# Leaving out TensorE's filler matmuls behind the scores of the last unit, in an eight-core graph-network kernel

**Profile.** How to read it: one execution, slowest core, us unless ns; L and a number is a source line. 1 busy time by engine, 2 the same in 40 slices (tenths; PEclk the granted TensorE clock), 3 DMA queues, 4 the chain that set the end, 5 groups by cost and what they waited for, 6 DMA issues and landing times.

```text
span 535.2 us, 15990 instructions; the slowest of 8 cores (532.6 to 535.2 us)
## 1 busy us (share of the span) xinstructions
PE 521.1 (97%) x5160; PEld 483.8 (90%) x5160; DVE 465.7 (87%) x1268; ACT 476.2 (89%) x1765; POOL 298.4 (56%) x482
## 2 busy tenths in 40 slices
PE   8999999999999999999999999999999999999993
PEld 8989989999999999999999999999999999998772
DVE  3576898989989999989999899898989889899986
ACT  4666899998899999999998999998899799999893
POOL 0035637574565576665655655667565528577652
PEclk9999999999999999999999999999999999999997
DMA  7985012220211210102101010001100111000001
GB/s 194 229 255 135 2 33 76 76 61 3 61 47 31 59 33 21 34 29 61 32 31 32 18 31 18 32 32 32 31 18 16 33 32 33 16 19 15 19 32 61
DMA packets 19266, 27.06 MB, mean 51 GB/s; under 512 B 3504, under 2 KB 18736, under 8 KB 19184
## 3 DMA queue, kind: packets, MB, share of 16 engines
q1 hardware_dynamic: 19184, 26.03, 17.4%
HBM read 19.44 MB, written 6.29 MB: 48 GB/s over the span
## 4 chain that ended last, share of the span: by engine, by line
PE 86%; DMA 5%; ACT 5%; issue 1%; DVE 1%; SPq 1%; POOL 1%; POOLq 0%; ACTq 0%; DVEq 0%
PE W L601 12%; PE W L602 12%; PE W L603 12%; PE W L764 7%; PE W L592 5%; PE W L594 5%; PE W L593 5%; PE S L682 5%; PE W L778 4%; PE W L703 4%; PE W L754 4%; PE S L689 4%; DMA xT<-in_xT 3%; ACT L L909 2%; PE W L721 2%; PE W L788 2%
## 5 line engine op out<-in xcount | busy, mean ns | idle before, releaser
L909 ACT ACTIVATE L<-W,mG 128x128 f32<-128x128 f32 x384 | 141.3, 418 | 2.7 <-DVE mG L1089 2.1
L1185 POOL TENSOR_TENSOR pT<-pT,rT 128x384 f32<-128x384 f32 x64 | 53.6, 855 | 99.6 <-DVE rT L1007 99.5
L909 ACT ACTIVATION_READ_ACCUMULATOR L<-W,mG 128x1 f32 x384 | 98.0, 259 | 0.0
L1080 DVE COPY_PREDICATED_SCALAR W<-nota,masked 128x512 f32 x96 | 70.9, 744 | 11.0 <-ACT W L898 10.5
L1201 POOL TENSOR_TENSOR hw<-th,rows 128x768 f32<-128x768 f32 x32 | 59.1, 1845 | 37.7 <-ACT th L893 37.0
L860 ACT ACTIVATE pT<-S,mT 128x128 f32<-128x128 f32 x192 | 69.5, 404 | 1.0 <-DVE mT L1000 0.8
L1089 DVE TENSOR_REDUCE mG<-W 128x4 f32<-128x512 f32 x96 | 65.1, 681 | 1.1
L917 ACT ACTIVATE ptG<-W 128x512 f32<-128x512 f32 x96 | 59.6, 638 | 5.5 <-PE W L764 5.2
L898 ACT ACTIVATE W<-W 128x512 f32<-128x512 f32 x96 | 57.2, 619 | 1.1 <-PE W L754 0.8
L764 PE MATMUL W<-ident,L 128*128 128x128 f32 x384 | 57.1, 274 | 0.8 <-ACT L L909 0.5
L1000 DVE CUSTOM_DVE_ANT_0 S<-S,nota 128x128 f32<-128x128 f32 x192 | 49.9, 316 | 1.7 <-PE S L682 1.6
(11 more groups left out here) (167 smaller groups left out, 1877.7 us busy)
## 6 DMA issues: line engine op xcount, KB each, us to landing
x<-in_x SPq DMA_DIRECT2D x16, 192.0 KB, 3.5
mid<-tail SPq DMA_DIRECT2D x16, 192.0 KB, 2.4
x<-mid SPq DMA_DIRECT2D x16, 192.0 KB, 2.6
out<-tail SPq DMA_DIRECT2D x16, 192.0 KB, 2.0
xT<-in_xT SPq DMA_DIRECT2D x13, 192.0 KB, 3.5
ws<-in_L_gnn_Wq SPq DMA_DIRECT2D x6, 192.0 KB, 5.6
ws<-in_L_gnn_Wk SPq DMA_DIRECT2D x6, 192.0 KB, 6.2
ws<-in_L_gnn_Wv SPq DMA_DIRECT2D x6, 192.0 KB, 7.0
```

What stands on the lines that cost most here:

```text
L909: done = av(L[:, v % NL, a, :], bank[f"logits{t}", v][:, i * 128:(i + 1) * 128], ACT.Exp, bias=mG[:, v % NG, a:a + 1], accum_out=lG[:, v % ...
L1080: vec.copy_predicated(four(bank[f"logits{t}", v][:, :]), nota[:, v % GRAPHS, :].unsqueeze(1).to_broadcast([128, GB, 128]), masked[:, :].un ...
```

**Starting point.**

| what | value |
| --- | --- |
| median of 3 runs | 537.19 us (536.55 to 537.85) |
| the profiled execution | 537.1 us, span 535.2 us on the slowest core |
| spans of the 8 cores | 532.6 to 535.2 us |
| TensorE (PE) busy | 521.1 us, 97% of the span |
| ScalarE (ACT) busy | 476.2 us, 89% |
| VectorE (DVE) busy | 465.7 us, 87% |
| GpSimd (POOL) busy | 298.4 us, 56% |
| chain that ended last | PE 86%, DMA 5%, ACT 5% |
| mean granted TensorE clock of the 8 cores | 0.994 to 0.997 |

**Reference program.**

```python
# attention (L0, L2): 6 heads of 64, mask from adj
q, k, v = heads(x @ Wq + bq), heads(x @ Wk + bk), heads(x @ Wv + bv)
probs = softmax(q @ k.T / sqrt(64) + where(adj, 0, NEG))
att = (probs @ v) @ Wf + bf
# graph attention (L1, L3): 12 heads of 32
h = einsum('bnd,ade->bane', x, W); th = tanh(h)
a = th @ w_src + swap(th @ w_dst)
a = softmax(where(adj, leaky_relu(a, 0.2), -999))
o = elu(concat_heads(a @ h + b))
gate = sigmoid(x @ H_w.T + H_b)
gat = gate * o + (1 - gate) * x
# per layer
x = layernorm(x + layer(x))
```

**Modification.** The steps `warm@25` to `warm@55` are taken out of TensorE's list. The 25 fillers at the start stay, and so do all other steps, their order and their banks. The lists of the other engines are the same, and no wait of another step changes, since a filler's bank has no reader.

```diff
-h_proj@29:1 warm@25:5 context@31:5 gate_proj@29:2 y_T@30:5 out_proj@31:1 h_proj@30:5 gat_probs_T1@28:4 src_dst@29:3
+h_proj@29:1 context@31:5 gate_proj@29:2 y_T@30:5 out_proj@31:1 h_proj@30:5 gat_probs_T1@28:4 src_dst@29:3
 gat_probs_T2@28:0 gate_proj@30:2 gat_probs_T0@28:3 y_T@31:0 logits0@29:5 logits1@29:1 logits2@29:2 weighted_T@28:4
-src_dst@30:0 h_proj@31:3 o_back@28:0 warm@26:4 warm@27:4 warm@28:4 logits2@30:5 logits1@30:3 warm@29:4
-gat_probs_T0@29:2 gat_probs_T2@29:4 logits0@30:2 warm@30:6 warm@31:6 warm@32:6 warm@33:6 warm@34:6 src_dst@31:1
-gat_probs_T1@29:4 warm@35:6 warm@36:6 warm@37:6 weighted_T@29:1 warm@38:4 logits0@31:4 o_back@29:0 logits1@31:3
-gate_proj@31:1 gat_probs_T1@30:5 warm@39:6 gat_probs_T0@30:2 logits2@31:1 warm@40:6 warm@41:6 gat_probs_T2@30:2
-warm@42:6 warm@43:6 warm@44:6 warm@45:6 gat_probs_T0@31:4 warm@46:6 warm@47:6 warm@48:6 warm@49:6 gat_probs_T1@31:3
-weighted_T@30:2 warm@50:5 gat_probs_T2@31:5 o_back@30:1 warm@51:0 warm@52:0 warm@53:0 weighted_T@31:5 warm@54:2
-warm@55:2 o_back@31:2
+src_dst@30:0 h_proj@31:3 o_back@28:0 logits2@30:5 logits1@30:3 gat_probs_T0@29:2 gat_probs_T2@29:4 logits0@30:2
+src_dst@31:1 gat_probs_T1@29:4 weighted_T@29:1 logits0@31:4 o_back@29:0 logits1@31:3 gate_proj@31:1 gat_probs_T1@30:5
+gat_probs_T0@30:2 logits2@31:1 gat_probs_T2@30:2 gat_probs_T0@31:4 gat_probs_T1@31:3 weighted_T@30:2 gat_probs_T2@31:5
+o_back@30:1 weighted_T@31:5 o_back@31:2
```

**After the run.** About level: a run takes 0.39% more time than it did.

Without the 31 fillers the kernel took 538.79 us (median of 9 runs, 538.6 to 539.51) against 537.19 us before: ratio 1.0039, 95% interval 1.0028 to 1.005. That is 1.6 us slower by the two medians and 2.1 us by the ratio. The profiled execution took 538.75 us; its slowest core, core 1, has a span of 536.7 us.

A forecast was written before the change was run, and what follows sets the result against it. ScalarE was taken to set the pace in the last 35 us. Half-speed groups 2.28 us, less 0.39 us fillers, less about 0.4 us hidden, plus 0.6 us earlier fall: +2.1 us, 539.3 us, between 536.5 and 542.0 us.

The forecast's parts named there:

- a fall of TensorE's clock: From 517 to 521 us, without fillers, TensorE's clock was expected to fall to half speed on at least some cores.
- A gain that it subtracted: Near the end, taking out the one filler on the chain of waits was to save 0.39 us, part of it waiting.
- most fillers cost nothing: In the last 35 us, most fillers fill time in which TensorE would wait for ScalarE anyway; removal brings little by itself.
- the groups of the last 6 us: Chain groups at half speed cost another 2.28 us; less 0.39 us of fillers and about 0.4 us hidden by ScalarE, 1.5 us.
- a fall near 508 us: An earlier fall of TensorE's clock, held possible near 508 us, for which 0.6 us was added.
- The strongest way to the other side: To the kernel's end the clock holds at 1.00: 536.8 us or a little lower; chances 0.30 same, 0.10 faster.

**Why the prediction was right on the time, and which of its steps were off.**

The prediction was 539.3 us, slower with a chance of 0.60; the measured time is 538.79 us, slower by 0.39% (ratio 1.0039, 1.0028 to 1.005). The mechanism, a fall of TensorE's clock, was right. A gain that it subtracted was not there, and it had the loss mostly in the wrong place.

In what follows, the logits are the matmuls of L754, the transposes those of the softmax's exponentials (`gat_probs_T0` to `T2`, L764), and the products those of the weights so gained with the heads (`weighted_T`, L778). The line numbers of the kernel without the fillers are lower by 3: L761 is L764 of before, L775 is L778, L785 is L788.

**The main cause is TensorE's clock.** In the profiled execution with the fillers it stays at 1.00 (2.4 GHz) from 500 us until TensorE has nothing left to do. Without them it falls to 0.50 (1.2 GHz) on all eight cores between 504 and 512 us, and on four cores (0, 2, 5 and 7) a second time behind 518 us. Real work that the kernel's end waits for then takes up to 1.8 times as long. Shown: the stretch from `logits0@30`, the logits ahead of the first gap of 1.5 us, to the last matmul takes 19.53 to 19.59 us with all fillers and 20.91 to 21.52 us without, which is 1.3 to 2.0 us more, and the kernel took 1.6 us more in its median. With 15 of the 31 fillers left, those in the three longest gaps (1.3 to 1.5 us) and in one of about 0.6 us, the kernel took 537.16 us against 537.28 us (ratio 0.9988, 0.997 to 1.0007); the stretch took 19.53 to 19.64 us on the seven cores whose clock held, and 20.70 us on the one whose clock fell. With only the other 16 left it took 539.12 us (ratio 1.0028, 1.001 to 1.0046), and the clock fell on all eight cores. The number of filler matmuls is about the same, 75 and 80: the time goes with the clock. In the first of these two kernels TensorE stood idle again at the high clock, for instance 1.00 us ahead of the last products, and nothing was lost, so idle time by itself is not the cause.

The Trainium skill, "TensorE: Matmul & The Clock Gate", section "What's actually happening", says that "the default state is throttled, and activity releases the throttle". By that rule the trace agrees: in the slow stretch TensorE was busy 1.94 and 2.00 us of two slices of 2 us, and then the clock was back.

**That most fillers cost nothing was right; that one of them cost something was not.** The prediction subtracted 0.39 us for a filler that the chain of waits shows between two real groups. In the last 9.6 us before TensorE's end, from the last transposes of unit 30 on, the kernel before had 14 fillers with 70 matmuls. Core 1 without them, whose clock had returned by then, shows the same length, 9.63 us against 9.60 us. These are the two ends of that stretch, of the slowest core in either trace; before:

```profile
516.75 0.63 PE L764 MATMUL W<-ident,L 128*128 128x128 f32 x4
...
525.80 0.55 PE L788 MATMUL W<-ident,oT 128*128 128x128 f32 x3
```

and after:

```profile
518.24 0.63 PE L761 MATMUL W<-ident,L 128*128 128x128 f32 x4 [0.56 <-ACT ptG L914]
...
527.32 0.55 PE L785 MATMUL W<-ident,oT 128*128 128x128 f32 x3 [0.60 <-ACT oT L921]
```

The filler that the chain showed stood between the products and the next transposes. These are the two groups, before:

```profile
521.10 0.86 PE L778 MATMUL W<-ptG,ha 128*32 128x128 f32 x24
521.90 0.45 PE L619 MATMUL W<-blank 128*128 128x128 bf16 x5
522.39 0.63 PE L764 MATMUL W<-ident,L 128*128 128x128 f32 x4
```

and after:

```profile
522.61 0.86 PE L775 MATMUL W<-ptG,ha 128*32 128x128 f32 x24
523.90 0.63 PE L761 MATMUL W<-ident,L 128*128 128x128 f32 x4 [0.43 <-issue]
```

With and without it the transposes start 1.29 us behind the products. In place of the filler there are 0.43 us of idle time, which the profile puts down to no other engine; what ends it stays open. So taking the filler out gained nothing, and the 0.39 us should not have been subtracted.

**The step that missed is the place of the fall.** The prediction put 1.5 us of the cost into the groups of the last 6 us, and 0.6 us into a fall near 508 us that it held for possible. It was the other way round on the core that ended last in the profile. There the fall came at 509.5 to 510 us, and the whole loss lies between 510.2 us and 518.2 us: 8.03 us from the products of unit 29 to the last transposes of unit 30, against 6.58 us before, which is 1.45 us. The last 9.6 us lost nothing. All that TensorE did at the start of that stretch ran slowly: the 24 products took 1.51 us instead of 0.86 us, and the nine matmuls of the gate projection of unit 31 (`gate_proj@31`) started 0.32 us apart instead of 0.18, so that they took 2.9 us instead of 1.6 us. The projection is the largest part. The transposes of unit 30 stand behind it in TensorE's list, and ScalarE, which had set the pace here, waited 1.0 us for them; VectorE waited 1.9 us for the projection. That the projection carries the loss is read from the traces; no run slowed it alone.

On the four cores whose clock fell again late, the loss is split. On cores 0, 2 and 7 it is 0.4 us ahead of the products of unit 29, 0.4 to 0.5 us in the stretch with the gate projection, and 0.9 to 1.0 us in the last groups; on core 5 it is 0.4, 0.9 and 0.6 us. The last of these three parts is what the prediction had described.

The spacing of these matmuls can be set beside the same page of the Trainium skill, section "Wait — 56ns, not 53.3ns?", which gives columns divided by the clock, plus 2.5 ns at the high level. As an estimate from it, 384 columns start 320 ns apart at 1.2 GHz and 162.5 ns apart at 2.4 GHz. The trace agrees on the first (0.32 us) and shows 0.17 to 0.18 us for the second, so this work slows by 1.8 times here and not by 2.

**That the sum came out so near is in part luck.** The prediction put 1.5 us late and 0.6 us early, and took off 0.39 us that was not there. Either fall alone costs about as much as both: with only fillers 25 to 37 kept the clock held until 516 us and fell late, ratio 1.0031 (1.0019 to 1.0043), and with only fillers 38 to 55 kept it fell early and held late, ratio 1.0022 (1.0013 to 1.0031). With none it is 1.0039, and the two added would give 1.0053. The traces suggest why, and do not settle it: of the five cores whose mean clock from 512 to 516 us was lowest (0.50 to 0.69) four did not fall again, and the three that were back sooner (0.80 to 0.92) all did. Why a given core falls when it does, within 4 us, was not settled; the cores run the same program on other graphs, and they differ in it in every run here.

**The strongest way to the other side, as the prediction named it, was that the clock holds because some matmul comes every two microseconds or less. It did not come to pass.** The matmuls did come so often: the longest idle time of TensorE ahead of the first fall was 1.52 us on any core. The clock fell all the same.

**What to carry to other kernels.**

In the last microseconds of a kernel, or wherever another engine sets the pace, look at the granted clock beside TensorE's busy share. Fillers in gaps in which TensorE would wait anyway cost nothing here (9.60 us with them against 9.63 us without), and leaving all 31 out cost 1.6 us of 537. Fill early and late gaps both, the longest first: filling the early ones alone only moved the fall back (ratio 1.0031, against 1.0039 with none). With 15 of the 31 fillers, in three of the longest gaps and a short one, the time was that of the kernel before (ratio 0.9988, 0.997 to 1.0007), though one core of eight in its profile still lost 1.1 us to a fall of the clock. Real work moved into a gap can hold the clock there, but it leaves a gap where it was: with no fillers and the gate projection moved into the first gap, the first fall was gone on seven cores, a later and longer one came, and the ratio was 1.0043 (1.0029 to 1.0057). The same move with the late fillers kept was not run.

**What the runs showed of the hardware that was not expected.**

- The clock fell although TensorE never stood still for more than 1.52 us at a time; on core 1, from 506 to 510 us, with the fall at the end, it was busy 1.54 us.
- Fillers themselves are in the way once the clock is down. In the kernel that kept 15 fillers in four gaps, core 4 had the clock fall just ahead of the first 25 filler matmuls, and they took 2.87 us instead of 1.56 us on core 5. Core 4:

```profile
505.72 2.87 PE L619 MATMUL S<-blank 128*128 128x128 bf16 x25
508.39 0.31 PE L745 MATMUL W<-identb,pieces 128*72 128x128 bf16 x1
```

  The real matmul at 508.39 us came 1.2 us late for it: 3.05 us behind the logits ahead of the fillers, against 1.89 us on core 5. In the kernel with the other 16 fillers, on core 5, 15 filler matmuls that take 1.0 us at the high clock took 1.81 us just ahead of the products of unit 29; these came 4.24 us behind the same logits, against 3.41 us in the kernel before.
- One and the same program had its clock down on one core and not on the other seven (the kernel with 15 fillers in four gaps). The fall came ahead of the first filler kept, where fillers 25 to 29 are out; in the kernel before, which has them, no core fell. Whether they would have held it on that core was not run.
